# Two thirds of the query products in groups of four heads, with the tokens stationary

**Profile.** The page is one execution under the profiler, slowest core; times in us unless marked ns, Lnnn a source line. Parts: engine busy times, 40 slices in busy tenths (PEclk is TensorE's granted clock), DMA queues, the critical chain, the costliest instruction groups (busy, mean ns, idle before and its releaser), DMA issues.

```text
span 210.1 us, 4096 instructions; the slowest of 8 cores (206.2 to 210.1 us)
## 1 busy us (share of the span) xinstructions
PE 203.3 (97%) x1334; PEld 183.2 (87%) x1334; DVE 159.9 (76%) x414; ACT 134.4 (64%) x316; POOL 0.9 (0%) x8
## 2 busy tenths in 40 slices
PE   6995999999999999999999999999999999999994
PEld 6995999999999999998788887888888888886974
DVE  1784667657686866899678987898897997986794
ACT  5033444545544445666698988988989989879440
POOL 1000000000000000000000000000000000000000
PEclk9998899999999999999999999999999999999999
DMA  5999399767899999929788789959968823323001
GB/s 108 303 286 331 131 283 338 240 211 205 236 168 231 335 331 247 350 97 255 245 184 239 169 116 356 297 165 318 255 127 220 308 71 89 103 54 115 34 0 50
DMA packets 17588, 43.08 MB, mean 205 GB/s; under 512 B 2208, under 2 KB 2720, under 8 KB 16928
## 3 DMA queue, kind: packets, MB, share of 16 engines
q1 hardware_dynamic: 15552, 36.00, 61.1%
q10 hardware_dynamic: 2016, 6.82, 9.5%
HBM read 42.55 MB, written 0.26 MB: 204 GB/s over the span
## 4 chain that ended last, share of the span: by engine, by line
PE 89%; DMA 6%; SPq 2%; DVE 1%; issue 0%; DVEq 0%
PE bank L950 21%; PE bank L880 21%; PE bank L875 14%; PE bank L994 9%; PE bank L984 7%; PE bank L966 7%; DMA w_raw<-wq 6%; PE bank L974 3%; PE bank L1019 1%; PE bank L1086 1%; PE bank L1000 1%; SPq L242 1%; PE bank L1036 1%; SPq L281 1%; PE bank L901 1%; PE bank L1080 1%
## 5 line engine op out<-in xcount | busy, mean ns | idle before, releaser
L950 PE MATMUL bank<-w_hi,hcat 128*128 128x512 f32 x128 | 45.5, 436 | 0.0
L880 PE MATMUL bank<-hcat,w_hi 128*128 128x256 f32 x240 | 44.9, 288 | 0.0
L880 PEld LDWEIGHTS bank<-hcat,w_hi 128*128 128x128 f32 x240 | 37.2, 191 | 0.0
L875 PE MATMUL bank<-h,w_raw 128*128 128x128 f32 x256 | 32.7, 282 | 2.4 <-DMA w_raw<-wq 2.4
L880 PE MATMUL bank<-hcat,w_lo 128*128 128x256 f32 x120 | 33.9, 283 | 0.0
L875 PEld LDWEIGHTS bank<-h,w_raw 128*128 128x128 f32 x256 | 31.3, 198 | 2.6 <-DMA w_raw<-wq 2.5
L372 ACT ACTIVATE work<-kT 128x512 f32<-128x512 f32 x15 | 9.5, 631 | 30.3 <-DVE kT L608 30.3
L950 PEld LDWEIGHTS bank<-w_hi,hcat 128*128 128x128 f32 x128 | 23.9, 189 | 4.9 <-DVE v L714 0.4
L616 DVE TENSOR_SCALAR qT<-bank,vec,gain 128x128 f32<-128x128 f32 x32 | 11.7, 406 | 18.0 <-ACT work L365 16.1
L950 PE MATMUL bank<-w_lo,hcat 128*128 128x512 f32 x64 | 25.3, 395 | 0.0
L880 PEld LDWEIGHTS bank<-hcat,w_lo 128*128 128x128 f32 x120 | 22.9, 191 | 0.0
(11 more groups left out here) (146 smaller groups left out, 338.1 us busy)
## 6 DMA issues: line engine op xcount, KB each, us to landing
wv_raw<-wv SPq DMA_DIRECT2D x32, 256.0 KB, 7.7
wo_raw<-wo SPq DMA_DIRECT2D x32, 256.0 KB, 4.1
w_raw<-wq ACTq DMA_DIRECT2D x13, 512.0 KB, 7.6
w_raw<-wk SPq DMA_DIRECT2D x12, 512.0 KB, 6.2
w_raw<-wmod_late SPq DMA_DIRECT2D x4, 1024.0 KB, 7.8
w_raw<-wk SPq DMA_DIRECT2D x8, 256.0 KB, 11.2
w_raw<-wq SPq DMA_DIRECT2D x3, 512.0 KB, 13.3
wv_raw<-wmod_early SPq DMA_DIRECT2D x4, 256.0 KB, 7.8
```

What stands on the lines that cost most here:

```text
L875: return mm(q_place(n), raw_pair[:, SLOT["q", n // 2], n % 2, k, :], h[:, k, 0:OWN], start=k == 0, stop=k == KT - 1)
L880: last = mm(k_place(n), lhs[:, s, n % 2, k, :], hcat[:, k, rhs], start=k == 0 and i == 0, stop=k == KT - 1 and i == 2)
L950: last = mm(v_bank[t][:, :], hcat[:, k, lhs], rhs[:, s], start=k == 0 and i == 0, stop=k == KT - 1 and i == 2)
```

**Old kernel.**

| quantity | value |
|---|---|
| median of 3 runs | 210.12 us (209.57 to 210.42) |
| the profiled execution's own time | 211.91 us |
| its span (slowest core) | 210.1 us (all cores 206.2 to 210.1) |
| busy: TensorE, its weight loads | 97%, 87% |
| busy: VectorE, ScalarE | 76%, 64% |
| chain of work that ended last | TensorE 89%, Wq's DMA 6% |
| keys and queries, TensorE | about 22 to 93.3 us |

**Task.**

```python
mod = (silu(c) @ wmod).reshape(4, 6, 1, 512)        # sa, ca, ga, sb, cb, gb
ga, gb = sign(g) * maximum(abs(g), 0.25)
h = layernorm(x) * (1 + ca) + sa                    # x: 4 x 256 x 512
q, k, v = h @ Wq + bq, h @ Wk + bk, h @ Wv + bv     # 512 -> 32 heads * 128
q, k = rms_norm(q, gq), rms_norm(k, gk)             # over all 4096 columns
attn = softmax(q @ k.T / sqrt(128)) @ v             # per head
x = x + ga * (attn @ Wo + bo)
h = layernorm(x) * (1 + cb) + sb
x = x + gb * (h @ W.T + bias + LoRA(h))             # 8 adapters of rank 16
```

**Change tried.** Pairs 0, 1, 14 and 15 of the queries stay as they were. Pairs 2 to 13 form six groups of four heads. ScalarE and VectorE split their Wq into hi and lo in q_split, which shares its place with v. TensorE takes the 128 tokens of h as the stationary operand (hcat, hi or lo) and moves 512 columns of Wq, twelve products to a group. ScalarE copies the rows from the bank to SBUF, TensorE turns the four heads with four transposes, and ScalarE squares them and evicts them with gain and bias. VectorE no longer evicts these heads. A slot of Wq in the ring comes free when VectorE has subtracted, and the order of the three engines is written out anew by groups.

```diff
+DIRECT_Q = (0, 1, PAIRS - 2, PAIRS - 1)
+GROUPS = range(1, NG - 1)
...
+        with nc.sbuf_tensor("q_split", [P, 2, 2, KT, HPG * HD], F32R) as q_split:
+            pass
...
+        q_rows = early[:, 0:D]
...
         def q_place(n):
-            j = n % 2
-            return q_bank[j if n < 2 else (n // 2 + 1) % BANKS][:, j * OWN:(j + 1) * OWN]
+            p, j = divmod(n, 2)
+            if p not in DIRECT_Q:
+                return column_bank[:, n % HPG * OWN:(n % HPG + 1) * OWN]
+            return (bank[5] if n == 1 else Q_BANK[p])[:, j * OWN:(j + 1) * OWN]
+
+        def wq_part(p, part):
+            g, j = divmod(p, 2)
+            return q_split[:, g % 2, part, :, j * 2 * HD:(j + 1) * 2 * HD].rearrange("p k (j n) -> p j k n", j=2)
...
-                act.wait_ge(q_mm, p + 1)
+                if p in DIRECT_Q:
+                    act.wait_ge(q_mm, DIRECT_Q.index(p) + 1)
+                else:
+                    act.wait_ge(q_turned, p // 2)
...
-                slot = SLOT["q", p]
-                act.wait_ge(q_mm, p - RAW // 2 + 1)
+                slot, held = SLOT["q", p], p - RAW // 2
+                if held in DIRECT_Q:
+                    act.wait_ge(q_mm, DIRECT_Q.index(held) + 1)
+                else:
+                    act.wait_ge(wq_lo, held - 1)
                 act.dma_start(raw_pair[:, slot], wq[p]).then_inc(raw_in[slot], 16)
...
+            def hi_q(p):
+                act.wait_ge(raw_in[SLOT["q", p]], LANDED["q", p])
+                after(act, q_rows_mm, p // 2 - 2)
+                nc.scalar.activation(wq_part(p, 0), raw_pair[:, SLOT["q", p]], ACT.Copy).then_inc(wq_hi, 1)
+
+            def copy_rows(g):
+                act.wait_ge(q_rows_mm, g)
+                nc.scalar.activation(q_rows, row_bank[:, :], ACT.Copy).then_inc(q_rows_copied, 1)
+
+            def turned_q(g):
+                square_q(2 * g)
+                square_q(2 * g + 1)
+                act.wait_ge(gain_ready, 2)
+                for n in range(g * HPG, (g + 1) * HPG):
+                    nc.scalar.activation(qT[:, n], q_place(n), ACT.Identity, scale=gain[:, n:n + 1],
+                                         bias=gain_bias[:, n:n + 1]).then_inc(q_grouped, 1)
+
+            square_q(0)
+            square_k(0)
+            hi_head(4)
+            hi_head(5)
+            load_queries(3)
+            square_k(1)
+            for g in GROUPS:
+                a, b = 2 * g, 2 * g + 1
+                if g == 1:
+                    square_q(1)
+                    hi_head(6)
+                    hi_head(7)
+                    load_queries(4)
+                else:
+                    copy_rows(g - 1)
+                hi_q(a)
+                hi_w(a + 2)
+                hi_q(b)
+                square_k(a)
+                load_queries(a + 3)
+                if g > 1:
+                    turned_q(g - 1)
+                hi_w(b + 2)
+                if b + 3 < PAIRS:
+                    load_queries(b + 3)
+                square_k(b)
+            copy_rows(NG - 2)
+            hi_wv(0)
+            hi_wv(1)
+            square_k(PAIRS - 2)
+            turned_q(NG - 2)
+            square_q(PAIRS - 2)
+            hi_wv(2)
+            hi_wv(3)
+            hi_wv(4)
+            square_k(PAIRS - 1)
...
+            def lo_q(p):
+                dve.wait_ge(wq_hi, p - 1)
+                nc.vector.tensor_tensor(wq_part(p, 1), raw_pair[:, SLOT["q", p]], wq_part(p, 0).bitcast(F32), ALU.subtract).then_inc(wq_lo, 1)
...
-            for p in range(2, PAIRS - 1):
-                gain_q(p - 1)
-                add_k(p - 1)
-                if ("k", p + 1) in BY_HEAD:
-                    lo_head(2 * p + 2)
-                    lo_head(2 * p + 3)
+            for g in GROUPS:
+                a, b = 2 * g, 2 * g + 1
+                if g == 1:
+                    lo_head(6)
+                    lo_head(7)
+                    gain_q(1)
                 else:
-                    lo_w(p + 1)
-                bias_k(p)
-                if p % 2 == 0 and p > 2:
-                    add_q(p // 2 - 1)
+                    lo_w(b)
+                add_k(a - 1)
+                lo_q(a)
+                bias_k(a)
+                lo_q(b)
+                lo_w(a + 2)
+                bias_k(b)
+                add_k(a)
+                if g > 1:
+                    add_q(g - 1)
+            lo_w(PAIRS - 1)
+            add_k(PAIRS - 3)
             lo_wv(0)
             lo_wv(1)
+            bias_k(PAIRS - 2)
+            add_q(NG - 2)
             gain_q(PAIRS - 2)
             add_k(PAIRS - 2)
             dve.wait_ge(q_summed, NG - 2)
...
+            def query_rows(g):
+                pe.wait_ge(wq_lo, 2 * g)
+                after(pe, q_rows_copied, g - 1)
+                for k in range(KT):
+                    for i, (lhs, part) in enumerate(((0, 0), (S, 0), (0, 1))):
+                        last = mm(row_bank[:, :], hcat[:, k, lhs:lhs + OWN], q_split[:, g % 2, part, k, :],
+                                  start=k == 0 and i == 0, stop=k == KT - 1 and i == 2)
+                last.then_inc(q_rows_mm, 1)
+
+            def turn_rows(g):
+                pe.wait_ge(q_rows_copied, g)
+                pe.wait_ge(q_ready, 2)
+                after(pe, q_grouped, HPG * (g - 1))
+                for n in range(g * HPG, (g + 1) * HPG):
+                    last = nc.tensor.transpose(q_place(n), q_rows[:, n % HPG * HD:(n % HPG + 1) * HD], ident[:])
+                last.then_inc(q_turned, 1)
+
             def query_pair(p):
                 pe.wait_ge(raw_in[SLOT["q", p]], LANDED["q", p])
-                after(pe, q_ready, max(2 * (p - BANKS) + 2, 2) if p >= BANKS - 1 else 0)
+                if p > 1:
+                    pe.wait_ge(q_ready, 4)
                 for n in (2 * p, 2 * p + 1):
                     for k in range(KT):
                         last = queries(n, k)
...
-            for p in range(1, PAIRS):
-                key_pair(p)
-                query_pair(p)
+            key_pair(1)
+            query_pair(1)
+            for g in GROUPS:
+                key_pair(2 * g)
+                if g > 1:
+                    turn_rows(g - 1)
+                key_pair(2 * g + 1)
+                query_rows(g)
+            key_pair(PAIRS - 2)
+            turn_rows(NG - 2)
+            query_pair(PAIRS - 2)
+            key_pair(PAIRS - 1)
+            query_pair(PAIRS - 1)
...
+                if n // 2 in DIRECT_Q:
+                    pe.wait_ge(q_ready, 2 * DIRECT_Q.index(n // 2) + n % 2 + 1)
+                else:
+                    pe.wait_ge(q_grouped, n - HPG + 1)
```

More of the change, by code:

```diff
@@ L107, in adaln_block @@
         gain = sb("gain", [P, H])
+        gain_bias = sb("gain_bias", [P, H])
         c_sb = sb("c_sb", [P, KT])
@@ L159, in adaln_block @@
         xT_bank, shift_bank, scale_bank = bank[2:4], bank[6:8], bank[4:6]
-        k_bank, q_bank = bank[0:BANKS], bank[4:8]
+        k_bank, row_bank, column_bank = bank[0:BANKS], bank[7], bank[5]
+        Q_BANK = {0: bank[4], 1: bank[6], PAIRS - 2: bank[6], PAIRS - 1: bank[4]}
         rms_bank, rk_bank = bank[3], bank[2]
@@ L188, in adaln_block @@
         q_mm, q_squared, q_ready, q_summed = sem("q_mm"), sem("q_squared"), sem("q_ready"), sem("q_summed")
+        wq_hi, wq_lo, q_rows_mm, q_rows_copied, q_turned, q_grouped = (
+            sem("wq_hi"), sem("wq_lo"), sem("q_rows_mm"), sem("q_rows_copied"), sem("q_turned"), sem("q_grouped"))
         rms_mm, rms_var, rms_root, rms_ready = sem("rms_mm"), sem("rms_var"), sem("rms_root"), sem("rms_ready")
@@ L294, in _ @@
             sp.dma_start(row_bc[:, :, :], rows.rearrange("(o a) d -> o a d", o=1).to_broadcast([P, 2, D])).then_inc(rows_in, 16)
-            sp.wait_ge(q_mm, PAIRS)
+            sp.wait_ge(q_mm, len(DIRECT_Q))
+            sp.wait_ge(wq_lo, 2 * len(GROUPS))
             sp.wait_ge(w_lo_done, H - 2)
@@ L388, in load_queries @@
             def load_queries(p):
-                slot = SLOT["q", p]
-                act.wait_ge(q_mm, p - RAW // 2 + 1)
-                act.dma_start(raw_pair[:, slot], wq[p]).then_inc(raw_in[slot], 16)
-            for p in range(1, PAIRS):
-                square_q(p - 1)
-                if p == 1:
-                    square_k(0)
-                if ("k", p + 1) in BY_HEAD:
[L398 to L411, removed]
+                slot, held = SLOT["q", p], p - RAW // 2
@@ L637, in _ @@
             nc.vector.tensor_tensor(gain[:, :], vec[:, VEC_GQ, :], vec[:, VEC_GK, :], ALU.mult).then_inc(gain_ready, 1)
+            dve.wait_ge(gain_ready, 1)
+            nc.vector.tensor_tensor(gain_bias[:, :], gain[:, :], vec[:, VEC_BQ, :], ALU.mult).then_inc(gain_ready, 1)
             nc.vector.tensor_scalar(silu[:, 1], silu[:, 2], ROOT_SIGN, None, ALU.mult).then_inc(silu_halved, 1)
@@ L643, in _ @@
             bias_k(1)
-            for p in range(2, PAIRS - 1):
-                gain_q(p - 1)
-                add_k(p - 1)
-                if ("k", p + 1) in BY_HEAD:
```

(21 more changed lines are left out.)

**Predicted.** TensorE was taken to bound the key and query projection without ever waiting. From 210.1 us, 2.1 us came off for six shorter groups and 0.9 us went back for late landings and the first group: 208.9 us, range 207.6 to 211.2.

**After the run.** The kernel now needs 2.0% more time.

The changed kernel takes 215.35 us (median of 6 runs, 213.14 to 229.90) against 209.99 us (209.45 to 211.04). In two of the six runs, those of 229.75 and 229.90 us, two cores of one die had a mean granted clock of 0.87; the other four give a ratio of 1.0202, with a 95% interval of 1.0138 to 1.0265, so the changed kernel is about 4.2 us slower. The profiled execution took 213.39 us; its cores spanned 208.2 to 211.6 us. The execution of the kernel before that was profiled took 211.91 us, more than any of its timed runs, and its two slowest cores had waited for a first Wq (2.35 and 1.87 us). The regrouped pairs are twelve of sixteen, so three quarters of the query products and not the two thirds of the title.

The account below looks back on a forecast made before the run.

Parts of the forecast that it names:

- Twelve products take 2.75 us, four transposes 0.4 us, a group of four heads gets 0.35 us shorter, six groups 2.1 us.: Query projection on TensorE: a group falls from 3.5 to 3.15 us, saving 2.1 us over six groups.
- All of it is on the path, because TensorE never waits here.: Key and query projection: TensorE is busy throughout, so the whole 2.1 us saving shortens the kernel.
- ScalarE's 7.8 us and VectorE's 7.6 us fit into a group of 9.0 us.: Query groups: ScalarE's work rises from 4.2 us, VectorE's from 6.6, and both still fit into a group.
- TensorE stalls if the Wq lands after about 8.7 us.: Wq transfer of a group's second pair: requested about 7.3 us before ScalarE's split; landings took 4.7 to 10.2, median 7.6.
- 0.9 us for late landings and the first group.: Query groups: 0.9 us taken back from the saving for late Wq landings and the first group's start.
- The way to the slow side that was named: Query groups: late landings hold ScalarE's queue, three or four groups stall about 1 us each, 211.3 us; slower: chance 0.21.

Follow-up runs that it names:

- four variants of the changed kernel: Changed kernel with Wq of pair 3 requested earlier, last key bias moved up, both moves, or eight extra products in the first wait: 227.47, 226.8, 227.9, 227.52 us.

**Why the prediction was wrong.**

The forecast was 208.9 us with a range up to 211.2; measured were 215.35 us, and by the ratio of 1.0202 the changed kernel takes 2.0%, or 4.2 us, more than the kernel before.

The main cause: the products did become shorter, but now ScalarE and VectorE have more to do ahead of them and behind them, and at both edges of the stage TensorE stands still for that. The weights of the first group have to be split first: TensorE waited 1.51 to 2.23 us for them on all eight cores, and on three of them the clock then fell to 1.2 GHz for a while. Behind the stage the squares of the last pairs come later, and with them the norm and the softmax, by 1.6 to 2.0 us up to the end. The sum for the slowest core, from the traces, beside the course of each core before: -2.3 (shorter groups) + 2.2 (first wait) + 1.5 (lower clock) + 1.2 (a late Wq, and the slower first products after each wait) + 2.0 (behind the values) = +4.6 us. The two stretches of that core grew by 2.8 us (72.7 for 69.9, from the first split key pair to the values) and 2.0 us (118.8 for 116.8, behind them), 4.8 us together; by the ratio of the runs the kernel took 4.2 us more.

Step by step:

- "Twelve products take 2.75 us, four transposes 0.4 us, a group of four heads gets 0.35 us shorter, six groups 2.1 us." Right. The products started 2.75 us before what follows them (43.59 to 46.34 us), the transposes took 0.35 us (49.22 to 49.57), and a group came every 8.94 us instead of 9.32, which makes 2.3 us over six groups.
- "All of it is on the path, because TensorE never waits here." This step failed. It was true of the kernel before in this stage, which multiplied queries by weights as they landed and needed no work of ScalarE and VectorE ahead of the query products. The change removed just this slack: TensorE now stood idle for 1.7 to 3.4 us between the first split key pair and the values, on every core.
- "ScalarE's 7.8 us and VectorE's 7.6 us fit into a group of 9.0 us." Right for the steady groups: the two engines were busy for 8.0 and 7.8 us of 8.94 (43.59 to 52.53 us), and four groups ran without a wait on every core. It is no answer to the first one. There the splits of two query pairs come on top of the splits of the next key pairs in a row. With pairs 2 and 3 put back to plain products a wait of 0.91 or 0.92 us stood before the new first group on every core, and on none had ScalarE waited for a transfer in the 10 us ahead of it.
- "TensorE stalls if the Wq lands after about 8.7 us." The mechanism was right, the place was not. The only late one in the steady part, the Wq of pair 11, landed after 9.7 to 10.0 us on three of eight cores and cost TensorE 0.65 to 0.97 us there; where it took 8.6 us or less TensorE did not wait. The costly one is at the start: TensorE reaches the first group 10.65 us after its first split key pair (20.11 to 30.76 us on the slowest core), and the weights must be there some 2.3 us before that (a rounding of 1.06 and a remainder of 1.23 us). The Wq of pair 3 came at 30.6 us there. The DMA engines were 94% busy from 20 to 30 us. Requesting this Wq 2.8 us sooner brought it 2.1 us sooner, made the Wk of pair 3 late instead (waits of 0.69 and 0.34 us on core 4), and left TensorE's wait at 1.5 to 2.2 us.
- "0.9 us for late landings and the first group." This term was mis-sized: idle time and restarts were 1.8 us on the best core and 3.4 us on the slowest. The clock was not in the sum at all. It added 1.5 to 1.6 us on the three cores on which it fell (10.5 to 10.6 us from the first group to the second, 9.0 to 9.1 on the others).
- The end of the stage was not looked at: no term of the sum stands for it, and it measured 1.6 to 2.0 us. ScalarE now has eight small operations for the last group (87.55 to 89.9 us on the slowest core) before it squares query pair 14. VectorE evicts this pair and adds up behind it, and TensorE waited 0.95 us for the sum of the keys' squares, where it did not wait before. From the first values to the first weighing of values it took 14.5 instead of 12.85 us. Squaring pair 14 first took the wait off the key sum, put 0.39 us before the query sum, and gave 0.3 to 0.4 us back. With the last two key pairs' sums left out (beside the first group's splitting), values to end took about 1.5 us less on cores 4 to 7, at a reduced clock.
- The way to the slow side that was named, three or four late landings in steady groups for 211.3 us, was the wrong one, and its size too small.

That the waits at the edges are the loss is shown in the traces at full clock, where with the clock's fall behind them they close the stretch up to the values to 0.1 us on cores 0 and 5 and to 0.3 to 0.7 us on the others; behind the values 1.6 us are found ahead of the first weighing, of which TensorE's own waits are 1.0 to 1.2 us. With the first group's splitting left out the wait was gone on all cores and did not come back further on, and with the last sums left out as well no wait was left up to 112 us; the kernel without the splitting took 226.75 us beside 228.32 us for the changed kernel on a chip of reduced clock, where the wait was only 0.27 to 1.16 us and the stretch up to the values did not come out shorter. What is not shown is that a kernel without these waits would beat the kernel before at full clock: these kernels ran at a reduced clock alone. Nor is it settled how much of the first wait the transfers and how much the fill of the pipeline make on a given core: 0.91 us is the one measure of the fill, 1.02 us (ScalarE waiting for Wq on the slowest core) the one of the transfers, and they overlap with other work.

**What to carry to other kernels.**

A saving per repetition has to be set against what the first and the last repetition newly wait for. When operands that were used as they landed must first pass two other engines, work out for the first one when it lands, add both operations, and compare that with the moment at which the main engine arrives, which the change itself can make earlier. Then do the same for whatever stands behind the last repetition in the helping engines' queues.

**What the runs showed that was not expected.**

- A single wait of about 2 us was enough for the lower clock on some cores: of the waits near 30 us, seven (1.62 to 2.41 us) were followed by it, nine of 1.63 to 2.41 us were not. In the kernel before, core 0 waited 2.35 us for Wq, had a mean clock of 0.87 from 20 to 30 us, and was the slowest core (210.1 us, the others 206.2 to 208.2); core 1 waited 1.87 us and kept its clock.
- The same change had the other sign where all cores ran at a reduced clock: 228.32 us against 230.84. TensorE came to the first group later, and the wait was 0.27 or 0.28 us on six of eight cores; but the slower four cores also had a mean clock of 0.877 against 0.864, so the edit's own part is open. On another chip four variants of the changed kernel took 226.8 to 227.9 us beside 230.21 us, on the slower cores with a mean clock of 0.89 against 0.87.
- Asking for one transfer sooner while the DMA engines were full did not shorten the wait: the first group waited 1.48 to 2.22 us beside 1.51 to 2.23, because another tensor now came late. The kernel took 211.05 us beside 208.55 us for the kernel before, on the four cores whose clock was less reduced.
